# A gated delta-rule layer on one core: the order of work on ScalarE in the first step, of the decays on VectorE, and of the last output units on TensorE

## What was changed

ScalarE: in step 0, the four exponentials of the second half of the heads are issued behind the taps of units 6 and 7 and the copy of the next step's weights. VectorE: `finish_decays` of step n (for n of 1 and more) is issued in period n, behind `convolve(n, 2)` and the additions to the output, no longer at the end of period n - 1. Tail: output units 0 and 1 of the last step are projected ahead of the sum over squares, where it was unit 0 alone, and the addition of unit 1 comes behind the first two tiles of the normalization.

```diff
@@ ScalarE, period
                 inverse_norms(n)
-                if not n.at_least(1):
-                    decays(1, range(EARLY))
                 for u in (6, 7):
                     tap3(n, u)
                 if not n.last():
                     split(n.next())
+                if not n.at_least(1):
+                    decays(1, range(EARLY))
@@ VectorE, period
                 convolve(n, 2)
                 if two is not None:
                     add_out(two, (0, 1))
+                if n.at_least(1):
+                    finish_decays(n)
                 inverse_rows(n)
                 convolve(n, 3)
                 normalize(n)
...
                     gate_output(before, 0)
                     gate_output(before, 1)
-                if not n.last():
-                    finish_decays(n.next())
@@ VectorE, tail
-            add_out(Step(NK - 1), (0, 1), last_bank)
+            add_out(Step(NK - 1), (0,), last_bank)
             dve.wait_ge(s_rst, 1)
             nc.vector.reciprocal(small[:, 56:64], small[:, 24:32]).then_inc(s_rst, 1)
             dve.wait_ge(s_tl, 16 * 5)
             for t in range(TILES):
-                if t in (4, 6):
+                if t in (2, 4, 6):
                     add_out(Step(NK - 1), (t // 2,), last_bank)
@@ TensorE, tail
-            project_out(Step(NK - 1), (0,), final=True)
+            project_out(Step(NK - 1), (0, 1), final=True)
 
             pe.wait_ge(s_sqs, 2 * NK)
             for t in range(TILES):
                 ins = mm(pj[0][:, t:t + 1], sqsum[:, t * P:(t + 1) * P], ones[:, 0:1], start=True, stop=True)
             ins.then_inc(s_sst, 1)
-            project_out(Step(NK - 1), (1, 2, 3), final=True)
+            project_out(Step(NK - 1), (2, 3), final=True)
```

## The computation

```python
qkvz = einsum('bsh,ph->bsp', layernorm(x), W_qkvz)        # 16 key heads, 32 value heads of 128
mixed = silu(causal depthwise convolution, 4 taps, of q, k, v)
q, k = l2norm(q), l2norm(k)                               # each key head serves two value heads
g = -exp(A_log) * softplus(a + dt_bias); beta = sigmoid(b)
# for every row t:
state = state * exp(g_t)
delta = beta_t * (v_t - k_t @ state)
state = state + outer(k_t, delta)
o_t = q_t @ state
core = o * rsqrt(mean(o * o) + eps) * (1 + norm_w) * silu(z)
x = x + core @ W_out.T
# then cross attention over ctx_2048, then a ternary-weight FFN, each with layernorm and residual
```

## Baseline

| what | before |
|---|---|
| time, median of three (lowest to highest) | 788.18 us (786.33 to 789.08) |
| profiled execution: its own time, its span | 791.2 us, 789.4 us |
| TensorE busy | 719.7 us (91%) |
| VectorE busy | 644.6 us (82%) |
| ScalarE busy | 506.3 us (64%) |
| GpSimd busy | 502.5 us (64%) |
| mean granted TensorE clock | 0.965 |

### Profiler output for the unedited kernel

The page is one execution under the profiler, slowest core; times in us unless marked ns, Lnnn a source line. Parts: engine busy times, 40 slices in busy tenths (PEclk is TensorE's granted clock), DMA queues, the critical chain, the costliest instruction groups (busy, mean ns, idle before and its releaser), DMA issues. The chain is left out here.

```text
span 789.4 us, 16979 instructions
## 1 busy us (share of the span) xinstructions
PE 719.7 (91%) x5330; PEld 584.0 (74%) x5330; DVE 644.6 (82%) x1240; ACT 506.3 (64%) x907; POOL 502.5 (64%) x1024
## 2 busy tenths in 40 slices
PE   5977689999999999999999999999999998785788
PEld 4645368877787878787878787878787877673478
DVE  4858849988898989898989898989898988648783
ACT  3666867676768585858585849495858676123671
POOL 3504878487878787878787878787878773220100
PEclk9989899999999999999999999999999999976979
DMA  3200030203030303020202020212121118100001
GB/s 99 68 0 28 1 93 29 68 1 96 1 93 0 93 7 86 13 80 13 80 16 77 27 67 29 64 33 60 35 59 38 32 39 296 33 1 1 2 0 54
DMA packets 54258, 37.80 MB, mean 48 GB/s; under 512 B 39120, under 2 KB 43472, under 8 KB 53840
## 3 DMA queue, kind: packets, MB, share of 16 engines
q1 hardware_dynamic: 54224, 37.38, 16.3%
HBM read 32.12 MB, written 5.24 MB: 47 GB/s over the span
## 5 line engine op out<-in xcount | busy, mean ns | idle before, releaser
L781 DVE SCALAR_TENSOR_TENSOR arena<-bank,w_tap,arena 128x504 f32<-128x504 f32 (+2 forms) x384 | 254.1, 724 | 30.1 <-ACT arena L485 27.5
L378 POOL TENSOR_TENSOR sub_t<-sub_a,sub_x 128x126 f32<-128x126 f32 (+22 forms) x476 | 181.0, 380 | 85.3 <-DVE sub_a L817 46.8
L380 POOL TENSOR_TENSOR sub_x<-sub_x,sub_t 128x126 f32<-128x126 f32 (+22 forms) x476 | 186.5, 392 | 37.3
L1033 PE MATMUL bank<-x_hi,w_split 128*128 128x512 f32 x512 | 191.7, 423 | 10.2 <-DVE core L866 5.6
L1033 PEld LDWEIGHTS bank<-x_hi,w_split 128*128 128x128 f32 x512 | 98.9, 193 | 47.4 <-DVE arena L781 15.1
L1182 PE MATMUL bank<-w_out,core 128*128 128x256 f32 x512 | 123.5, 391 | 4.4 <-DVE core L866 2.2
L485 ACT ACTIVATE arena<-bank,w_tap 128x512 f32<-128x512 f32 x128 | 85.9, 686 | 43.9 <-PE bank L1033 43.9
L1182 PEld LDWEIGHTS bank<-w_out,core 128*128 128x128 f32 x512 | 97.8, 194 | 20.8 <-DVE attn L875 2.8
L1033 PE MATMUL bank<-x_lo,w_split 128*128 128x512 f32 x256 | 102.0, 399 | 0.0
L1033 PE MATMUL bank<-x_hi,wz_split 128*128 128x512 f32 x256 | 93.6, 418 | 7.5 <-DVE arena L781 6.9
L396 POOL TENSOR_TENSOR sqsum<-sqsum,osq 128x1024 f32<-128x1024 f32 x32 | 76.6, 2393 | 32.8 <-DVE sub_x L744 15.3
(11 more groups left out here) (152 smaller groups left out, 1361.2 us busy)
## 6 DMA issues: line engine op xcount, KB each, us to landing
w_raw<-in_w_qkv SPq DMA_DIRECT2D x16, 512.0 KB, 3.6
w_out<-in_w_out SPq DMA_DIRECT2D x16, 257.0 KB, 3.2
wz_raw<-in_w_z SPq DMA_DIRECT2D x16, 256.0 KB, 2.8
sub_x<-in_eye SPq DMA_DIRECT2D x16, 256.0 KB, 2.7
scr_x<-sub_x SPq DMA_DIRECT2D x16, 256.0 KB, 2.0
xinv<-scr_x SPq DMA_DIRECT2D x128, 32.0 KB, 2.2
arena<-in_w SPq DMA_DIRECT2D x2, 1024.0 KB, 5.5
attn<-in_x SPq DMA_DIRECT2D x2, 512.0 KB, 4.0
```

The lines of the kernel that those rows point to most:

```text
L378: nc.gpsimd.tensor_tensor(sub_t[:, 0:c, 0:r], a_col, x_row, ALU.mult).then_inc(s_sub, 1)
L380: nc.gpsimd.tensor_tensor(sub_x[:, 0:c, s + 1:], sub_x[:, 0:c, s + 1:], sub_t[:, 0:c, 0:r], ALU.subtract).then_inc(s_sub, 1)
L781: ins = nc.vector.scalar_tensor_tensor(out, pre, w_tap[n.slot][:, blk * TAPS + tap:blk * TAPS + tap + 1], out, ALU.mult, ALU.add)
L1033: ins = mm(out, split[:, a, col(kc)], x[:, kc, x_cols], start=(k == 0), stop=(k == len(terms) - 1))
```

## Forecast, written ahead of the run

Each of three stretches has its own limit: step 1's weights at the start, nearly always busy TensorE in steady steps, VectorE's wait in the tail. 788.2 - 5.3 + 1.5 + 0.3 = 784.7 us; predicted 784.8, range 781.8 to 788.0.

## On the chip

Slower: a run takes 1.8% more time than it did.

| what | before | after |
|---|---|---|
| median, six runs each | 787.81 us | 803.47 us |
| lowest to highest | 786.33 to 789.08 us | 796.77 to 808.83 us |
| ratio, 95% interval | | 1.018, 1.0125 to 1.0236 |
| profiled execution: its time, its span | 791.2, 789.4 us | 796.77, 795.0 us |
| VectorE busy | 644.6 us | 656.7 us |

The change made the kernel 1.8% slower. The ratio leaves out the slow execution of 808.83 us, which is over 1.5% above the quickest, so it is lower than the quotient of the two medians. The profiled execution of after is the quickest of the six; they scatter over 12 us, more than four times as widely as those of before.

What follows compares the result with a forecast made beforehand.

Steps and rivals of the forecast that it cites:

- The step that failed: Steady steps: decays go where VectorE idles 1.54 us, need about 1.9 us, so transpose and substitution's matrix come 0.35 us later.
- the prediction's last line: Whole kernel: predicts 784.8 us, range 781.8 to 788.0; the sum before it gives 784.7 us.
- TensorE would wait 1.5 us longer in all: Steady steps: TensorE's wait for the substitution grows 0.17 us in each of 14 steps; +2.4 us at most, likelier +1.5.
- The start: Steps 0 and 1: TensorE gets step 1's weights and VectorE's additions earlier; -5.3 us.
- 3.3 us from ScalarE's order: Start: with taps and weight copy ahead of four exponentials, VectorE's long run up to 81.47 us starts about 3.3 us earlier.
- 2.0 us from moving the decays away: Start: finishing step 1's decays, 79.45 to 81.47 us, leaves VectorE's run ahead of additions TensorE awaits; gives 2.0 us.
- The tail: End: VectorE waits for the sum over squares instead of output unit 1; the 0.69 us addition moves but counts; about +0.3 us.
- The other side of the forecast: Steady steps: decays overrun idle time by 0.6 us in 14 steps, adding 8.4 us: 791.6 us; slower by over 0.3%: 0.08.

## Afterwards

### Why the prediction was wrong

**The main cause.** The kernel became slower because the decay operations on VectorE (the three multiplications of the summed decays by beta and the mask) were moved to where GpSimd adds up squares, and are held there until its operation in flight ends. An operation that takes 0.41 us in the free took 2.65 us, one of 0.69 us up to 2.81 us; eight of them in the profiled execution cost the 13 repeated steps 12.8 us (39.63 us a step against 38.64 us), more than the 6.5 us that the start gained. Shown from both sides: with the new place as the only change the kernel took 812.1 us against 790.2 us for the kernel before; with everything but the new place 784.8 us; with the decays some 5 us earlier, still ahead of the substitution, 782.2 us; with the additions of squares nearly taken out 782.6 us, while the same cut in the kernel before gained nothing (ratio 1.0005). With the same additions issued in quarters, the held operations lost 0.56 and 0.43 us in place of 2.24 and 2.07 us, and the kernel took 788.8 us against 789.6 us.

How it works is seen in one step of the changed kernel. The program has no wait between the two: the decays wait for ScalarE's exponentials and for each other alone. The first decay operation (L717) runs from 208.96 to 209.64 us. GpSimd's first addition starts at 209.09 us and takes 2.83 us in place of 2.4 us, as if it had waited for the end of the first decay operation; the second decay operation (L720), from 209.55 us on, waits for that addition, and the third (L725) for GpSimd's second. The operations of the two engines go in turn: VectorE, which waits for a whole addition twice, needs 6.0 us for what took 1.8 us, while GpSimd loses 0.4 us at its first addition, next to nothing at the second (2.44 us) and 0.4 us at the subtraction behind them (2.82 us in place of 2.39 us). The six additions of the convolution that follow read one input from PSUM, and they take 3.89 us beside GpSimd's 2.82 us subtraction, no more than elsewhere. The Trainium skill, "SBUF — State Buffer", sections "SBUF: two separate sides" and "Who interferes with whom", puts it as a rule: the pair of SBUF ports that VectorE and GpSimd share is "an exclusive lock, not a bandwidth split"; of a VectorE instruction with two inputs in SBUF and a GpSimd instruction that reads SBUF, the one that starts first has the pair for its whole length and the other waits; with at most one input in SBUF, and outside its 2-port modes, VectorE does not contend. By that rule a wait is bounded by one GpSimd operation; the trace agrees, with 2.24 us lost to operations of 2.4 us and 0.56 us lost to operations of 0.73 us.

**The step that failed** is the one that priced the decays in their new place: it said that they go where VectorE idles 1.54 us and need about 1.9 us there, so that only 0.35 us overrun. Both figures were read from VectorE's rows, the 1.9 us where GpSimd was in the short operations of the substitution. What GpSimd does in the new place was not asked. In the trace before, in one step, the decays in their old place and GpSimd beside them, then GpSimd beside the new place:

```profile
395.81 0.68 DVE L717 TENSOR_TENSOR decay<-decay,beta_keep  x1
396.41 0.41 DVE L720 TENSOR_TENSOR decay<-decay,beta_keep  x1
396.86 0.79 DVE L725 TENSOR_TENSOR decay<-decay,consts 128x512 f32 x1
...
395.74 1.36 POOL L378 TENSOR_TENSOR sub_t<-sub_a,sub_x 128x128 f32<-128x128 f32 x1
...
372.51 4.87 POOL L396 TENSOR_TENSOR sqsum<-sqsum,osq 128x1024 f32<-128x1024 f32 x2 [0.27 <-issue]
377.34 2.39 POOL L366 TENSOR_TENSOR w_split<-w_raw,w_split 128x1024 fp32r<-128x1024 f32 x1
```

The sign was there: the GpSimd operation that meets the first two decay operations takes 1.36 us, where those that meet none take 0.4 to 0.5 us. GpSimd's two additions of squares run from 372.5 to 377.4 us and its subtraction for the weights up to 379.7 us, while VectorE's idle time runs from 370.2 to 371.75 us: the decays, with 1.8 us from 370.2 us on, would have ended only 0.5 us ahead of the additions. That was no room, with steps that differ by up to 2 us; in the changed kernel the odd steps met the last substitution operations, and six of the seven even steps from step 2 to step 14 had operations held for a whole addition (the first of them, step 2, lost 0.6 us). What decides is when the additions start: 0.1 us behind the first decay operation in steps 4 and 6, where two operations are held, 0.7 us behind it in the even steps from 8 to 14, where one is held, and about 3 us behind it in the odd steps, when the decays are over. That the steps alternate because a held step also delays its own substitution, and with it the additions of the step behind, fits these starts, but no run tested it. A bound from the rows was at hand: each VectorE operation behind one operation of 2.4 us. (The total in the prediction's last line, 784.8 us, is 0.1 us above its sum; nothing hangs on it.)

**The other terms.** That TensorE would wait 1.5 us longer in all because work stands ahead of the substitution did not happen: with the collision gone the steps took 38.50 and 38.59 us, against 38.64 us (the first of these with the decays some 5 us earlier, the second with the additions of squares nearly taken out). The start was forecast at -5.3 us, 3.3 us from ScalarE's order and 2.0 us from moving the decays away from the additions of step 1. Measured up to the transpose of step 2 it was -6.5 us, but 0.8 us of this arose ahead of the first changed instruction (the exponential of the norms ended at 53.3 us, and at 54.0 us before), so that -5.7 us belong to the change. Counted in the same way ScalarE's order without the new place gave -5.5 us and the new place alone -1.7 us: the sum was close, its parts were not, and they do not add up, 5.7 us together where they give 5.5 and 1.7 us apart. That the total came out near the forecast is in part luck. The tail was forecast at +0.3 us; from the first output projection to the first normalization it took 13.0 us against 16.8 us in the profiled pair, but the clock was 1.0 against 0.60 for 8 us. With the old order of the tail the kernel with the new place alone took 13.7 us there, at a clock of 0.86, and the others with the new order 13.0 to 14.7 us. An effect of the tail's order is not shown.

**The other side of the forecast** was a slower kernel at 791.6 us, by an overrun of 0.6 us in each of 14 steps. The way was right, decays that overrun the idle time and reach TensorE through the substitution; the time lost was next to none in odd steps and, from step 4 on, 2.1 to 4.3 us in even ones. A held step is partly made good: the step behind it takes 37.4 us, and such steps took 37.9 to 38.4 us before. A pair of steps took 77.3 us before, 78.6 to 78.9 us with one operation held, and 81.3 to 81.4 us with two.

**The scatter** of 797 to 809 us may come from the number of held operations. As an estimate, if in all 13 steps every pair took 81.4 us, that would be 4.1 x 6.5 = 26.7 us more, and 787.8 - 6.5 - 0.7 + 26.7 = 807.3 us, near the longest execution measured. That the slower executions have more held operations is not shown: the one with a trace was the quickest. The same holds for the kernel with the new place alone, 801.6 us in the execution with a trace and 811.8 to 813.7 us in the other four.

### What to carry to other kernels

An operation does not keep its duration when it moves: before moving a VectorE operation with two SBUF inputs, read what GpSimd does in the new place, and for each such operation count up to one whole GpSimd operation of waiting. Put such work where GpSimd runs short operations, or cut GpSimd's long ones; here 5 us earlier was enough to turn +1.8% into -1%. Idle time on one engine's row is room only for operations that no other engine holds up.

### What the runs showed of the hardware

- A held operation shows as a long busy one, neither as idle time nor as a wait: VectorE's busy time rose by 12.1 us with the same instructions, and no wait of VectorE on GpSimd is listed for it. The sign is a maximum far from the median (2650 ns against 477 ns for the second decay operation).
- Neither side starves: after one operation in flight the other engine has its turn. GpSimd pays too, but less: 5.35 us for two additions of 2.4 us each.
- Four times as many GpSimd operations for the same additions cost more time in themselves, 0.73 us for a quarter of one that takes 2.40 us, and still paid in the changed kernel: a ratio to the kernel before of 1.000 in place of 1.018.
